# Graph layer with a selective scan on 50,000 nodes: the residual copied to the output by DMA, and the output's scatters turned into adding ones

## The chip, the cores and the metric

The kernel is one program on one NeuronCore of a Trainium2 chip. The metric is device time in microseconds (us) of one execution, from the first to the last instruction with what the launch adds around it. TensorE is called PE here, VectorE DVE, ScalarE ACT, GpSimd POOL and SyncE SP.

## What is computed

```python
edge_index = jnp.stack([src, dst])
h = jnp.maximum(_layernorm(x, axis=-1), 0.0)
x = x + _L0_gnn_ref(h, edge_index, edge_weight, node_vec, ...)

def _forward(x, edge_index, deg_noise, ...):                 # x is h here
    ...                                                       # proj, attention over 12,500 edges
    agg = jax.ops.segment_sum(proj[src] * attn[:, :, None], tgt, num_segments=n)
    h_local = _layer_norm(jax.nn.elu(agg + x + gat_b), ...)
    perm = jnp.argsort(deg + deg_noise, stable=True)
    y = _mamba(x[perm], ...)                                  # a scan over all nodes in sorted order
    h_attn = _layer_norm(x + y[inv], ...)
    gate = jax.nn.sigmoid(h_local @ wl.T + h_attn @ wg.T)
    h = gate * h_local + (1.0 - gate) * h_attn
    ff = jax.nn.relu(h @ ff1_w.T + ff1_b) @ ff2_w.T + ff2_b
    return _layer_norm(h + ff, ln2_g, ln2_b)
```

x has 50,000 rows of 256 fp32 (51.2 MB), and so has the output. The part that matters here is the last sum: the output row of a node is its row of x, plus the last layer norm times ln2_g, plus ln2_b.

## The kernel before, in words

**Preparation.** A first block of the program has two loops over the edges, each of NE = 49 iterations with two tiles of 128 edges. The first (names beginning ea_) gathers rows of x for the edges and projects them. The second (eb_), called the scatter loop here, adds the attention-weighted rows into a table in HBM, agg_table, with 50,176 rows of 260 fp32. An iteration i has two halves b. PE sums the rows of a tile that share a destination, ACT copies the sum to esum (L522, steps "sum0" and "sum1" of the semaphore eb_act), and POOL issues an accumulating indirect DMA (L424, compute_op=ALU.add). Before each one POOL waits until the one before it has landed, so all 98 scatters stand in one chain. ACT waits for the scatter of the same half one iteration back before it overwrites esum. DVE builds the indices and, between its steps, carries pieces of the sort that gives the node order perm: up to two compare-exchange stages in each of the first 44 iterations, and none in the last five. SP has nothing to do in this loop: its last work in the block is to fill agg_table with zeros (L352 to L355), long before.

**Main loop.** The sorted nodes are worked through in 98 chunks of 512. A chunk's period has 16 slots, and each engine has its program written out slot by slot. What an engine does beside the scan stands in tables of due slots (AT_POOL and the like, L902 to L909): an entry at places a step in slot at % 16, for a chunk that many periods off. The scan itself uses all slots: in slot s, DVE runs two scans over the product DB and the decays PSA (L1557), keeps the last column (L1561), and multiplies by CC (L1567). ACT writes PSA for the slot after (L1237); POOL writes DB = DXR * BB two slots ahead (L1092), over three buffers; SP loads DTR and DXR three slots ahead from rows kept in HBM (L1018).

POOL's order in the slots around the change, as its program has it (each slot begins with its DB product):

- slot 15: fg (L1111, OUT = OUT * ln2_g) and fo (L1119, OUT = OUT + XB), then four gathers from agg_table
- slot 1: dt1 and dtx1 (L1156, L1164)
- slot 3: out: the indices copied (L1126), then four indirect DMAs that write 128 rows of 1 KB each to the output (L1132)
- slot 6: loc (L1102), then xb (L1140, XB = x + ln2_b, from the gathered chunk X)
- slot 8: diff, then gx: four gathers of x for a later chunk (L1079), which waits for xb of three chunks back, as X has three buffers

A step of ACT, ap_f, writes OUT in slot 14 and waits for the output DMAs of the chunk before (L1248). At the very end POOL waits for all output DMAs (L1187).

Of the kernel before, what the change touches and what calls it, by code (L numbers as in the profile page):

```python
# [16 lines left out]
ALU = mybir.AluOpType  # L17
# [7 lines left out]
P = 128  # L25
D = 256
# [7 lines left out]
SUB = CH // P  # L34
# [58 lines left out]
def build(nc, a, out):  # L93
    N = a["x"].shape[0]
# [9 lines left out]
    with ExitStack() as ctx:  # L104
        ctx.enter_context(nc.allow_non_contiguous_dma(reason="vectors by channel, a few hundred words each"))

        def sb(name, shape, dt=F32, c=ctx):
            return c.enter_context(nc.sbuf_tensor(name, shape, dt))

        def sem(name):  # L110
            return ctx.enter_context(nc.semaphore(name))
# [3 lines left out]
        def alone(eng):  # L115


            eng.sem_inc(s_alone, 1)
# [27 lines left out]
        row_bc = sb("row_bc", [P, 2, D])  # L146
        LN2G, LN2B, GATB, FF2B = range(4)
# [4 lines left out]
        with p1:  # L152
# [64 lines left out]
            s_noise = sem("s_noise")  # L217
            s_table = sem("s_table")
            s_zero = sem("s_zero")
            s_const = sem("s_const")  # L220
            s_setup = sem("s_setup")
            s_prep_pe = sem("s_prep_pe")
# [22 lines left out]
            eb_act = Steps(sem("eb_act"), "sum0 sum1")  # L245

            NE = ET // 2
# [78 lines left out]
            @block.sync  # L326
            def _(sp):

                sp.wait_ge(s_const, C_DST)
                for tile, name in ((src_i, "src"), (dst_i, "dst")):  # L330
                    if full_e:
                        sp.dma_start(tile[0:full_e, :], a[name][0:full_e * ET].rearrange("(p t) -> p t", t=ET))\
                          .then_inc(s_edges, 16)
                    if rest_e:
                        sp.dma_start(tile[full_e:full_e + 1, 0:rest_e],
                                     a[name][full_e * ET:E].rearrange("(p t) -> p t", p=1)).then_inc(s_edges, 16)

                sp.wait_ge(s_const, C_ABLK)
                for h in range(NH):
                    rows_h = slice(h * FOUT % P, h * FOUT % P + FOUT)  # L340
                    for j, name in enumerate(("gat_a_src", "gat_a_tgt")):
                        sp.dma_start(a_blk[rows_h, h * FOUT // P, j, h:h + 1],
                                     a[name][h, :].rearrange("(f o) -> f o", o=1)).then_inc(s_weights, 16)

                sp.wait_ge(s_const, C_KEYS)
                sp.dma_start(KI[0:full_n, 0, 0, :], a["noise"][0:full_n * CH].rearrange("(p t) -> p t", t=CH))\
                  .then_inc(s_noise, 16)
                if rest_n:
                    sp.dma_start(KI[full_n:full_n + 1, 0, 0, 0:rest_n],
                                 a["noise"][full_n * CH:N].rearrange("(p t) -> p t", p=1)).then_inc(s_noise, 16)  # L350

                for i in range(0, table_len, zero_len):  # L352
                    m = min(zero_len, table_len - i)
                    sp.dma_start(table[:, i:i + m], zeros[:, 0:m]).then_inc(s_table, 16)
                sp.wait_ge(s_table, 16 * table_dmas)  # L355

            @block.gpsimd
            def _(pool):
# [471 lines left out]
        NG = D // DPG  # L830
# [7 lines left out]
        def group(s):  # L838
# [3 lines left out]
        X = sb("X", [P, 3, SUB, D])  # L842
# [22 lines left out]

        YV = sb("YV", [P, HALVES, CH])
        AG = sb("AG", [P, SUB, AW])
        XB = sb("XB", [P, SUB, D])
        F1 = sb("F1", [P, FF // P, CH])
        RS = sb("RS", [P, SUB, D])  # L870
        DIFF = RS[:, :, :].rearrange("p (h u) n -> p h (u n)", h=HALVES)
# [1 line left out]
        OUT = sb("OUT", [P, SUB, D])  # L873
# [17 lines left out]
        s_out = sem("s_out")  # L891
# [12 lines left out]
        AT_ACT = dict(ln_p=-17, ap_p=-16, h0T0=-14, h0T1=-14, xcp0=-12, xcp1=-12, z0=-11, z1=-11, silu=-9, rd=-8,  # L904
                      sp0=-7, sq0=-7, sp1=-5, sq1=-4, exp=15, ln_l=16, ap_l=17, hLT0=18, hLT1=18, ln_a=17, ap_a=17,
                      hAT0=19, hAT1=19, tanh=24, f0=25, f1=26, f2=26, f3=27, ln_f=29, ap_f=30)
        AT_POOL = dict(gx=-24, dt0=-6, dt1=1, ga=-1, loc=6, diff=24, xb=22, fg=31, fo=31, out=35, dtx0=-6, dtx1=1)
        AT_SP = dict(rd=-7, bc=-3, st0=-3, st1=4)
        AT_PE = dict(y0=4, y1=9, y2=13, y3=16, D0=2, D1=12)  # L909
        USES = dict(h0T0=(-14, 1), h0T1=(-14, 0), in0=(-13, 1), in1=(-12, 0), in2=(-11, 2), in3=(-11, 1), cv0=(-11,  # L910
# [24 lines left out]
        ])  # L935
        a_pool = Placed(sem, "a_pool", [
            (AT_POOL["loc"], "loc"), (AT_POOL["fg"], "fg"), (AT_POOL["fo"], "fo"), (AT_POOL["out"], "idx_o"),
            (AT_POOL["xb"], "xb"), (AT_POOL["diff"], "diff"), (AT_POOL["dt0"], "dt0"), (AT_POOL["dtx0"], "dtx0"),
            (AT_POOL["dt1"], "dt1"), (AT_POOL["dtx1"], "dtx1"), (AT_POOL["gx"], "idx"),
        ])  # L940
        a_pe = Placed(sem, "a_pe", [(USES[what][0], what) for what in uses])
# [41 lines left out]
        def due(at, s, on):  # L983

            return at % NG == s and -(at // NG) in on
# [77 lines left out]
        def _(pool):  # L1063
# [18 lines left out]
            def slot(c, m, s, on, was):  # L1082
# [32 lines left out]
                if due(at, s, on):  # L1115
                    cc = c - at // NG
                    a_pool.wait(pool, cc, "fg")
                    alone(pool)
                    a_pool.done(nc.gpsimd.tensor_tensor(OUT[:, :, :], OUT[:, :, :], XB[:, :, :], ALU.add), "fo")  # L1119
                at = AT_POOL["out"]  # L1120
                if due(at, s, on):
                    cc = c - at // NG
                    if not first(cc):
                        pool.wait_ge(s_out, cc * (16 * SUB))
                    alone(pool)
                    a_pool.done(nc.gpsimd.tensor_copy(idx_o[:, :].rearrange("p (s o) -> p s o", o=1),  # L1126
                                                      perm[:, :, bass.ds(cc, 1)]), "idx_o")
                    a_pool.wait(pool, cc, "fo")
                    a_pool.wait(pool, cc, "idx_o")
                    alone(pool)  # L1130
                    for t in range(SUB):
                        nc.gpsimd.indirect_dma_start(  # L1132
                            out, bass.IndirectOffsetOnAxis(idx_o[:, t:t + 1], 0), OUT[:, t, :], None,
                            bounds_check=N - 1, oob_is_err=False).then_inc(s_out, 16)
                at = AT_POOL["xb"]
                if due(at, s, on):
                    cc, mm = c - at // NG, m - at // NG
                    a_pool.wait(pool, cc - 1, "fo")
                    alone(pool)
                    a_pool.done(nc.gpsimd.tensor_tensor(XB[:, :, :], X[:, mm % 3, :, :],  # L1140
                                                        row_bc[:, LN2B, :].unsqueeze(1).broadcast_to([P, SUB, D]),
                                                        ALU.add), "xb")
                at = AT_POOL["diff"]
                if due(at, s, on):
                    cc = c - at // NG
# [21 lines left out]
                if due(at, s, on):  # L1167
                    cc, mm = c - at // NG, m - at // NG
                    a_dve.wait(pool, cc - 1, "st_p")
                    a_pool.wait(pool, cc - 3, "xb")  # L1170
                    alone(pool)
                    a_pool.done(nc.gpsimd.tensor_copy(idx[:, mm % 3, :].rearrange("p (s o) -> p s o", o=1),  # L1172
                                                      perm[:, :, bass.ds(cc, 1)]), "idx")
                    a_pool.wait(pool, cc, "idx")
                    alone(pool)
                    for t in range(SUB):
                        gather(X[:, mm % 3, t, :], a["x"], mm % 3, t).then_inc(s_x, 16)
# [491 lines left out]
```

## Time and profile before

| what | value |
|---|---|
| time, median of 3 runs | 9037.28 us (9018.91 to 9041.68) |
| the profiled execution | 9032.77 us |
| its span, first to last instruction | 9030.9 us |
| busy: DVE, PE, POOL, ACT | 90%, 80%, 76%, 69% of the span |
| DMA over the span | 1292 MB, 143 GB/s |
| HBM read, written | 1057 MB, 226 MB |

The profile is of one execution. Busy shares are of the whole span, in which the preparation (to about 998 us) and the main loop differ much. "Idle before" of a group of instructions is the time its engine stood still just ahead of them, with what ended it. On POOL, DMA_INDIRECT is the time in which POOL itself works on the issue of an indirect DMA; the transfer comes after.

### The profile page before, as it was taken

The numbers are of one execution on the slowest core, as the hardware profiler recorded it, in microseconds if no ns is written. First come the engines' busy times: TensorE is split into PE (matmuls) and PEld (weight loads), VectorE is DVE, ScalarE is ACT, GpSimd is POOL, SyncE is SP. The second block draws the span as 40 slices with busy tenths as digits, with TensorE's granted clock in tenths as the row PEclk, the third lists the DMA queues.
The fourth block names the chain that finished last, engine by engine and source line by source line (L and its number), as shares of the span: only waits on it lengthen the run. The fifth ranks groups of instructions, "written<-read, shape, count | busy, mean of one in ns | idle before, by whom it ended". The sixth has DMA issues, their size and how long they took to land. (4 is left out here: it accounts for less than half of the span.)

```text
span 9030.9 us, 126307 instructions
## 1 busy us (share of the span) xinstructions
PE 7206.2 (80%) x26004; PEld 3682.6 (41%) x26004; DVE 8145.9 (90%) x13369; ACT 6206.5 (69%) x11880; POOL 6874.0 (76%) x4252
## 2 busy tenths in 40 slices
PE   7933388888888888888888888888888888888886
PEld 4721144444444444444444444444444444444443
DVE  7889499999999999999999999999999999999996
ACT  3510277777777777777777777777777777777775
POOL 4623478888888888888888888888788888888885
PEclk8755699999999999999999999999999999999998
DMA  7222355555555555555555555555555555555553
GB/s 288 72 22 25 69 153 155 151 153 153 149 153 154 150 153 149 153 151 153 152 149 153 151 153 152 149 153 151 151 152 149 154 150 151 148 150 157 148 154 90
DMA packets 674961, 1292.35 MB, mean 143 GB/s; under 512 B 97886, under 2 KB 112243, under 8 KB 674064
## 3 DMA queue, kind: packets, MB, share of 16 engines
q1 hardware_dynamic: 584296, 1086.78, 41.5%
q0 software_dynamic: 79968, 193.14, 8.6%
q14 instruction: 641, 5.25, 0.2%
q8 instruction: 256, 4.19, 0.2%
q10 hardware_dynamic: 9800, 2.99, 0.1%
HBM read 1057.38 MB, written 225.79 MB: 142 GB/s over the span
## 5 line engine op out<-in xcount | busy, mean ns | idle before, releaser
L1092 POOL TENSOR_TENSOR DB<-DXR,BB 128x1024 f32<-128x1024 f32 x1568 | 3671.8, 2360 | 928.8 <-DMA DXR<-dx_rows 819.0
L1557 DVE TENSOR_TENSOR_SCAN HS<-PSA,last_h,DB 128x512 f32<-128x512 f32 x3136 | 3862.7, 1277 | 372.0 <-ACT PSA L1237 159.6
L1237 ACT ACTIVATE PSA<-DTR,a_rep 128x512 f32<-128x512 f32 x3136 | 2109.9, 688 | 1017.1 <-DVE HS L1557 951.4
L1567 DVE TENSOR_TENSOR GS<-HS,CC 128x1024 f32<-128x1024 f32 x1568 | 1908.9, 1217 | 0.9
L1483 PE MATMUL PSW<-HAT,ff_w 128*128 128x512 f32 x1568 | 809.0, 657 | 66.5 <-ACT F L1381 57.0
L1405 PE MATMUL PSY<-GS,sel_y 128*32 128x512 f32 x6272 | 805.9, 624 | 48.2 <-issue 26.5
L1504 PE MATMUL PSW<-ident,H 128*128 128x128 f32 x784 | 192.4, 427 | 683.9 <-ACT RS L1290 612.0
L1510 PE MATMUL PSW<-H0T,in_w 128*128 128x512 f32 x1568 | 727.8, 607 | 8.3 <-ACT H0T L1299 6.8
L1498 PE MATMUL PSW<-ff_w,F 128*128 128x256 f32 x3136 | 709.3, 379 | 0.0
L1516 PE MATMUL PSW<-XCP,conv_d 128*128 128x512 f32 x1568 | 689.3, 592 | 0.0
L1498 PEld LDWEIGHTS PSW<-ff_w,F 128*128 128x128 f32 x3136 | 580.9, 190 | 70.8
L1132 POOL DMA_INDIRECT out_x<-OUT,idx_o x392 | 393.1, 1003 | 197.4 <-issue 190.8
L1079 POOL DMA_INDIRECT X<-in_x,idx x392 | 402.7, 1027 | 180.4 <-POOL idx L1172 90.7
L1483 PEld LDWEIGHTS PSW<-HAT,ff_w 128*128 128x128 f32 x1568 | 301.1, 205 | 562.1 <-issue 380.6
L1079 POOL DMA_INDIRECT AG<-agg_table,idx x392 | 397.6, 1014 | 103.9 <-issue 81.1
L1504 PEld LDWEIGHTS PSW<-ident,H 128*128 128x128 f32 x784 | 153.6, 223 | 764.8 <-issue 699.3
L1516 PEld LDWEIGHTS PSW<-XCP,conv_d 128*128 128x128 f32 x1568 | 296.8, 189 | 376.4 <-issue 371.9
L1405 PEld LDWEIGHTS PSY<-GS,sel_y 128*32 128x32 f32 x6272 | 171.1, 113 | 682.9 <-issue 435.3
L1510 PEld LDWEIGHTS PSW<-H0T,in_w 128*128 128x128 f32 x1568 | 287.7, 194 | 385.3 <-issue 366.8
L424 POOL DMA_INDIRECT agg_table<-esum,eidx x98 | 163.6, 1669 | 360.9 <-ACT esum L522 199.7
L1452 PE MATMUL PSW<-out_w,YV 128*128 128x256 f32 x1568 | 379.2, 385 | 46.7 <-DVE YV L1575 46.6
L1457 PE MATMUL PSW<-bias,ones_b 96*128 96x512 bf16 x196 | 92.5, 472 | 383.0 <-ACT OUT L1251 379.5
(219 smaller groups left out, 14230.3 us busy)
## 6 DMA issues: line engine op xcount, KB each, us to landing
DTR<-dt_rows SPq DMA_DIRECT2D x1568, 256.0 KB, 3.7
DXR<-dx_rows SPq DMA_DIRECT2D x1568, 256.0 KB, 4.8
agg_table<-zeros SPq DMA_DIRECT2D x98, 520.0 KB
dt_rows<-DT SPq DMA_DIRECT2D x196, 256.0 KB, 3.1
dx_rows<-DTX SPq DMA_DIRECT2D x196, 256.0 KB, 3.4
BB<-bc_rows SPq DMA_DIRECT2D x196, 256.0 KB, 4.5
CC<-bc_rows SPq DMA_DIRECT2D x196, 256.0 KB, 5.2
X<-in_x,idx POOLq DMA_INDIRECT x392
```

Of the source, the lines that this page charges most:

```text
L1079: return nc.gpsimd.indirect_dma_start(dst, None, table, bass.IndirectOffsetOnAxis(idx[:, r, s:s + 1], 0), bounds_check=N - 1, oob_is_err=F ...
L1092: c_pool.done(nc.gpsimd.tensor_tensor(DB[:, db_at(m1, s1), :, :], DXR[:, s1 % LDR, :].unsqueeze(1).broadcast_to([P, QN, CH]), BB[:, m1 % 2 ...
L1132: nc.gpsimd.indirect_dma_start(out, bass.IndirectOffsetOnAxis(idx_o[:, t:t + 1], 0), OUT[:, t, :], None, bounds_check=N - 1, oob_is_err=Fa ...
L1237: c_act.done(nc.scalar.activation(PSA[:, q, :], DTR[:, s1 % LDR, :], ACT.Exp, scale=a_rep[:, q, group(s1):group(s1) + 1]), f"a{q}_{s1}")
L1405: last = nc.tensor.matmul(PSY[32 * t:32 * t + 32, :], sel_y[:, e, :], GS[:, gs_at(m, s), q, :], start=False, stop=(e == 1 and q == QN - 1))
L1452: last = nc.tensor.matmul(w[:, t % 2 * D:t % 2 * D + D], YV[:, k, t * P:(t + 1) * P], out_w[:, k, :], start=False, stop=(t % 2 == 1 and k ...
L1483: last = nc.tensor.matmul(w[:, :], ff1_w[:, k, h * P:(h + 1) * P], HAT[:, k, :], start=(k == 0), stop=(k == HALVES - 1))
L1498: last = nc.tensor.matmul(w[:, t % 2 * D:t % 2 * D + D], F1[:, k, t * P:(t + 1) * P], ff2_w[:, k, :], start=False, stop=(t % 2 == 1 and k ...
L1510: last = nc.tensor.matmul(w[:, :], in_w[:, k, h * P:(h + 1) * P], H0T[:, k, :], start=(k == 0), stop=(k == HALVES - 1))
L1516: last = nc.tensor.matmul(w[:, :], conv_d[:, h, k, :], XCP[:, h, k:k + CH], start=(k == 0), stop=(k == TAPS - 1))
L1557: c_dve.done(nc.vector.tensor_tensor_scan(HS[:, q, :], PSA[:, q, :], DB[:, db_at(m, s), q, :], last_h[:, group(s), q:q + 1], ALU.mult, ALU ...
L1567: c_dve.done(nc.vector.tensor_tensor(GS[:, gs_at(m, s), :, :], HS[:, :, :], CC[:, m % 2, :, :], ALU.mult), f"g{s}")
```

## The change

During the scatter loop SP copies x to the output, in 49 DMAs from HBM to HBM of 1,021 rows each (the last 992), one for each iteration, issued when that iteration's "sum1" is done; SP waits for all of them before it leaves the block. The output's DMAs in slot 3 get compute_op=ALU.add and add to the rows that lie there. So fo adds ln2_b alone, and the step xb with its buffer XB is gone. The gathers gx wait for ACT's step relu (three chunks back) in place of xb.

```diff
@@ sync, first block, after the zeros of agg_table
+                share = -(-N // NE)
+                for n in range(NE):
+                    eb_act.wait(sp, n, "sum1")
+                    rows_n = slice(n * share, min(N, (n + 1) * share))
+                    sp.dma_start(out[rows_n, :], a["x"][rows_n, :]).then_inc(s_base, 16)
+                sp.wait_ge(s_base, 16 * NE)
@@ tables
-        XB = sb("XB", [P, SUB, D])
-        AT_POOL = dict(gx=-24, dt0=-6, dt1=1, ga=-1, loc=6, diff=24, xb=22, fg=31, fo=31, out=35, dtx0=-6, dtx1=1)
+        AT_POOL = dict(gx=-24, dt0=-6, dt1=1, ga=-1, loc=6, diff=24, fg=31, fo=31, out=35, dtx0=-6, dtx1=1)
@@ gpsimd, fo
-                    a_pool.done(nc.gpsimd.tensor_tensor(OUT[:, :, :], OUT[:, :, :], XB[:, :, :], ALU.add), "fo")
+                    a_pool.done(nc.gpsimd.tensor_tensor(OUT[:, :, :], OUT[:, :, :],
+                                                        row_bc[:, LN2B, :].unsqueeze(1).broadcast_to([P, SUB, D]),
+                                                        ALU.add), "fo")
@@ gpsimd, out
-                            bounds_check=N - 1, oob_is_err=False).then_inc(s_out, 16)
-                at = AT_POOL["xb"]
-                if due(at, s, on):
-                    cc, mm = c - at // NG, m - at // NG
-                    a_pool.wait(pool, cc - 1, "fo")
-                    alone(pool)
-                    a_pool.done(nc.gpsimd.tensor_tensor(XB[:, :, :], X[:, mm % 3, :, :],
-                                                        row_bc[:, LN2B, :].unsqueeze(1).broadcast_to([P, SUB, D]),
-                                                        ALU.add), "xb")
+                            bounds_check=N - 1, oob_is_err=False, compute_op=ALU.add).then_inc(s_out, 16)
@@ gpsimd, gx
-                    a_pool.wait(pool, cc - 3, "xb")
+                    a_act.wait(pool, cc - 3, "relu")
```

## Rows read from the trace of the kernel before

**Rows 1.** Stretches: length, busy us of engines (count), clock, DMA busy share, GB/s.
```profile
0.00:300.00 300.00, 229.55 (x951) 155.81 (x952) 235.45 (x729) 115.36 (x273) 150.04 (x201) 0.85 0.65 236
...
474.00:940.00 466.00, 143.20 (x362) 84.31 (x363) 432.14 (x1384) 39.76 (x99) 146.55 (x87) 0.51 0.23 25
940.00:998.00 58.00, 12.64 (x30) 7.12 (x30) 8.52 (x41) 3.38 (x9) 17.01 (x11) 0.50 0.24 25
...
1069.00:8955.00 7886.00, 6606.83 (x23723) 3272.81 (x23723) 7315.77 (x10726) 5906.50 (x11178) 6423.89 (x3794) 0.92 0.53 151
```

The engines' columns are PE, PE's weight loads, DVE, ACT and POOL, in this order.

**Rows 2.** Page, groups of instructions: busy us, mean ns, idle before, releaser; DVE.
```profile
L1557 DVE TENSOR_TENSOR_SCAN HS<-PSA,last_h,DB 128x512 f32<-128x512 f32 x3136 | 3862.7, 1277 | 372.0 <-ACT PSA L1237 159.6
...
L1567 DVE TENSOR_TENSOR GS<-HS,CC 128x1024 f32<-128x1024 f32 x1568 | 1908.9, 1217 | 0.9
```

**Rows 3.** Waits, whole span: us in total, times, longest us.
```profile
POOL DB L1092 <- DMA DXR<-dx_rows: 819.0, 324, 10.0
...
DVE HS L1557 <- POOL DB L1092: 19.2, 17, 8.4
```

**Rows 4.** POOL's groups by line and form, whole span.
```profile
L1111 POOL TENSOR_TENSOR OUT<-OUT,row_bc 128x1024 f32<-128x1024 f32 x98 | 230.7, 2354 | 42.8 <-ACT OUT L1251 42.7
L1140 POOL TENSOR_TENSOR XB<-X,row_bc 128x1024 f32<-128x1024 f32 x98 | 230.6, 2353 | 0.0
...
L424 POOL DMA_INDIRECT agg_table<-esum,eidx x98 | 163.6, 1669 | 360.9 <-ACT esum L522 199.7 <-DMA agg_table<-esum,eidx 118.6 <-DVE same L793 15.1
```

**Rows 5.** Lines L1132 and L424: duration ns min/median/max; DMA from issue to landing.
```profile
L1132 POOL DMA_INDIRECT out_x<-OUT,idx_o x392: 967/989/1070, 1242.7 to 9020.5; - x196
...
L424 POOL DMA_INDIRECT agg_table<-esum,eidx x98: 1539/1616/2260, 474.2 to 988.2; - x98
...
DMA to landing us min/median/max: 3.7/3.9/5.1
```

**Rows 6.** Timeline, one period, POOL slots 3 to 7: start us, us [idle before].
```profile
5027.26 1.06 POOL L1132 DMA_INDIRECT out_x<-OUT,idx_o  x1 [0.90 <-issue]
...
5031.22 0.98 POOL L1132 DMA_INDIRECT out_x<-OUT,idx_o  x1 [0.30 <-issue]
5032.22 2.37 POOL L1092 TENSOR_TENSOR DB<-DXR,BB 128x1024 f32<-128x1024 f32 x1
5035.04 4.67 POOL L1092 TENSOR_TENSOR DB<-DXR,BB 128x1024 f32<-128x1024 f32 x2 [0.45 <-DMA DXR<-dx_rows]
...
5041.53 2.35 POOL L1140 TENSOR_TENSOR XB<-X,row_bc 128x1024 f32<-128x1024 f32 x1
5043.85 4.67 POOL L1092 TENSOR_TENSOR DB<-DXR,BB 128x1024 f32<-128x1024 f32 x2
```

**Rows 7.** Timeline, the same period, DVE's scans of slot 6.
```profile
5036.81 2.47 DVE L1557 TENSOR_TENSOR_SCAN HS<-PSA,last_h,DB 128x512 f32<-128x512 f32 x2 [0.21 <-DVE GS L1567]
```

**Rows 8.** Timeline, the same two instructions in the first of 88 periods.
```profile
1564.10 2.39 POOL L1092 TENSOR_TENSOR DB<-DXR,BB 128x1024 f32<-128x1024 f32 x1
...
1568.62 1.29 DVE L1557 TENSOR_TENSOR_SCAN HS<-PSA,last_h,DB 128x512 f32<-128x512 f32 x1 [0.21 <-DVE GS L1567]
```

**Rows 9.** Timeline, the same in the last of them (three products run together).
```profile
8588.61 6.97 POOL L1092 TENSOR_TENSOR DB<-DXR,BB 128x1024 f32<-128x1024 f32 x3
...
8592.72 1.29 DVE L1557 TENSOR_TENSOR_SCAN HS<-PSA,last_h,DB 128x512 f32<-128x512 f32 x1 [0.21 <-DVE GS L1567]
```

**Rows 10.** Timeline, end of the scatter loop, ACT and POOL.
```profile
973.61 1.55 POOL L424 DMA_INDIRECT agg_table<-esum,eidx  x1 [3.13 <-ACT esum L522]
...
977.46 0.38 ACT L522 COPY esum<-ps_M 128x260 f32<-128x260 f32 x1 [4.33 <-DMA agg_table<-esum,eidx]
978.31 1.55 POOL L424 DMA_INDIRECT agg_table<-esum,eidx  x1 [3.16 <-ACT esum L522]
...
988.17 1.55 POOL L424 DMA_INDIRECT agg_table<-esum,eidx  x1 [3.16 <-DMA agg_table<-esum,eidx]
```

**Rows 11.** Timeline, the last output DMA of the run.
```profile
9020.48 0.98 POOL L1132 DMA_INDIRECT out_x<-OUT,idx_o  x1 [0.30 <-issue]
```

More of the change, by code:

```diff
@@ L219, in build @@
             s_zero = sem("s_zero")
+            s_base = sem("s_base")
             s_const = sem("s_const")
@@ L937, in build @@
             (AT_POOL["loc"], "loc"), (AT_POOL["fg"], "fg"), (AT_POOL["fo"], "fo"), (AT_POOL["out"], "idx_o"),
-            (AT_POOL["xb"], "xb"), (AT_POOL["diff"], "diff"), (AT_POOL["dt0"], "dt0"), (AT_POOL["dtx0"], "dtx0"),
+            (AT_POOL["diff"], "diff"), (AT_POOL["dt0"], "dt0"), (AT_POOL["dtx0"], "dtx0"),
             (AT_POOL["dt1"], "dt1"), (AT_POOL["dtx1"], "dtx1"), (AT_POOL["gx"], "idx"),
```

## The prediction, made before the change was run

> **What bounds the kernel now.** I began with the stretches. In the main loop DVE is busy 7315.8 of 7886.0 us [rows 1]. These busy times are unions of records, and in the period that I followed instruction by instruction DVE has no pause longer than about 1 us; it is the bound there, with its scans and the product after them [rows 2]. POOL is at 6423.9 of 7886.0. The waits tell whether POOL ever holds DVE: 19.2 us in 17 cases over the whole run, while POOL itself waits 819.0 us for DXR loads [rows 3]. So work taken from POOL can return at most those 19.2 us, and work added to POOL costs nothing until it eats the lead that POOL has over DVE at that place. That lead is the number to look for, slot by slot.
>
> The preparation is different. In the scatter loop two things run nearly level. DVE, with the sort, is busy 432.1 of 466.0 us in its first part [rows 1]. The scatters are a chain: 98 of them from 474.2 to 988.2 us, one each 5.3 us [rows 5]. Where the sort has run out, one takes 4.7 us: 1.55 us of issue and 3.15 us until the landing releases the next [rows 10]. That is 9.4 us for an iteration of two, against a mean of 10.5. So most iterations have only about a microsecond of slack towards the chain, and the last five none. Here a slower DMA costs time directly.
>
> **The change, part by part.** *Taken off:* xb, 98 times 2.35 us of POOL [rows 4], in slot 6. It lies before the products of slots 9 and 10 [rows 6], and POOL is not what DVE waits for there. Worth 0, and at most the 19.2 us above. *fo* gets a broadcast operand in place of XB. fg has just this form and takes 2.354 us [rows 4], so 0. *gx* waits for relu, which ACT did long before xb would have been due: 0. The three buffers of X and the slot of gx stay, so no gather starts earlier.
>
> *Output DMAs that add.* The main loop has no adding DMA, but the scatter loop has: its issue takes POOL 1.54 to 2.26 us, median 1.616, and 1.55 in the quiet end, against 0.989 for a plain one to the output [rows 5, 10]. I take 0.58 us more for each, between quiet end and median: 4 x 0.58 = 2.3 us in slot 3 of each period. Bounds: nothing, if the main loop's form is issued as cheaply as the plain one, and 4 x 0.68 = 2.7 us by the mean of 1669 ns that these issues take over the whole loop, beside the sort [rows 4].
>
> Who is behind these DMAs on POOL? The product for slot 6. In the period shown it starts the moment the fourth issue ends, and is ready at 5034.59; DVE starts that slot's scans at 5036.81 [rows 6, 7]. The lead is 2.2 us. The same subtraction gives 2.1 us in the first and 1.8 in the last [rows 8, 9] of 88 periods (6 to 93 of 98). Their mean is 2.0 us, and the least is 0.30, which I take as the time of the hand-over itself. So a delay of 2.3 us leaves DVE waiting 2.3 + 0.3 - lead wherever that is positive: on the mean over the 88 leads 0.72 us, a little above 0.6 because periods with a large lead give nothing back. The next products are safe: POOL then waited 0.45 us for DXR and now will not, and slots 7 and 8 have mean leads of 3.3 and 5.0 us by the same subtraction. From slot 7 on POOL is level again, as xb's 2.35 us are gone: the removed work pays the added, but after the place where it hurts. ACT's wait ahead of slot 9 doesn't absorb the stall, as ACT itself is released by DVE's scans. The sum is 98 x 0.72 = 70 us; bounds 0 and, with 2.7 us, about 105.
>
> The adding DMAs also load the DMA engines. In 940 to 998 us, with 11 such scatters and little else, the share is 0.24 [rows 1]: 0.24 x 58 / 11 = 1.3 us of every engine for one, so 5 us in each period of 7886 / 98 = 80.5 us, at most 0.06 on top of 0.53. The loads that land meanwhile are late by a microsecond or two at most; DXR of slot 7 is the nearest, and the late product covers it. I take 0, at most 15 us.
>
> *The copy.* 49 DMAs of 1.046 MB in the scatter loop. SP is idle there, so its waits hold up nobody: it waits on "sum1", and nothing is queued behind but further copies. What they meet is the DMA engines. While the zeros and weights move, 236 GB/s at a share of 0.65 [rows 1] are 22.7 GB/s for each busy engine of 16. If a copy is spread over all 16, each engine has 65.3 KB, or 2.9 us, and all 49 take 141 us of every engine within 514: there is bandwidth for it. But the scatter is latency-bound. "sum1" of an iteration ends at 977.46 + 0.38 = 977.84, and POOL issues the next scatter at 978.31 [rows 10]: copy and scatter start together each time, and the scatter's eight rows per engine come behind the copy's share. From nothing, if the engines interleave finely, to the whole 2.9 us; I take 2.0, as the copy is ahead by under a microsecond. One scatter in two is hit.
>
> By the Trainium skill, DMA: Bandwidth & Descriptors, section on queues, rings and completion order, an engine turns from one queue to the next only when a packet is through. If the copy's share is one such packet, the delay is nearer to the full 2.9 us and the sum of this part up to 142 us; no row here shows a packet of that size beside a scatter.
>
> With 2.0 us the chain takes 11.4 us per iteration. If it were alone, 49 x 11.4 = 559 us, 45 more than 514; if nothing absorbed any of it, 98 more. Iterations in which the sort's longer pieces hold DVE absorb theirs, the five last none. I take the middle, 70 us; bounds 0 and 49 x 2.9 = 142. The last copy is issued with the last pair of scatters and lands with them, so the wait on s_base adds 0.
>
> *The end.* The last four output DMAs [rows 11] are 2.3 us longer in issue and land a little later: 3 us.
>
> **Sum.** 70 + 70 + 3 = 143 us on the profiled execution's 9032.8 us gives 9176; the median of the runs is 4.5 us above that execution, so 9180 us, 1.6% more. Little of the change can pay it back.
>
> **Rivals.**
>
> *One DMA engine for the copy.* A copy's 1,021 rows may not be dealt out over the 16 engines. On one, a DMA takes 1.046 MB / 22.7 GB/s = 46 us, 49 of them 2257 us; begun at about 478 they end near 2735, and SP's wait keeps the main loop back from 998 to there: 10,775 us. Against it: every large transfer seen so far reaches high rates; for it, 1,021 is prime, so the rows can't be dealt out evenly. The Trainium skill, DMA: Bandwidth & Descriptors, on why a DMA increments its semaphore by 16, says that the number of engines is the largest one up to 16 that divides the slowest dimension, which would be one here unless software recuts the contiguous run first. No transfer of before goes from HBM to HBM, so rows don't decide it.
>
> *No slower: POOL's relief is what counts.* If an adding issue costs POOL under about 0.42 us more than a plain one in the main loop (4 x 0.42 = 1.7, the mean lead less the hand-over), slot 6 mostly holds, and POOL, lighter by 2.35 us, ends its part of the 19.2 us of waits; with copies that slip past the scatters the time is 9037 - 19 = 9018 to 9037 us. Against it: no adding issue in the trace is under 0.55 us more.
>
> *Only one of the two costs.* Copies hidden, main loop as forecast: 9110. Or scatters delayed and slot 6 holding: 9107.
>
> **How the numbers follow.** A difference of 0.3%, 27 us, is about what a measurement can tell from none. Both costs: 0.60. Only one, still slower by over 27 us: 0.14. Nothing measurable: 0.12. Faster by more than 27 us: 0.05, though by the waits it could hardly be. One engine: 0.09. So slower 0.83, same 0.12, faster 0.05. The bounds add up to 9037 + 0 and 9037 + 105 + 15 + 142 + 3 = 9302. The range 9055 to 9300 holds both-cost and one-cost cases and leaves out the one-engine case, the faster one and most of "nothing".
>
> **What would show it.** In the profile after: L1132 near 1.57 us; a wait of DVE's scans for POOL's DB of about 70 us, all in slot 6; periods of 81.2 in place of 80.5 us; POOL's busy time about level. In the scatter loop: L424's landing up to 5 to 6 us in one half and 3.9 in the other, and the last scatter near 1058 in place of 988.2. A copy that lands in 3 to 5 us is on all engines; one of 40 us or more, with SP waiting past 1,000 us, is the one-engine case. A DVE that shows no wait for DB, or a scatter chain that ends before 1,000 us, makes the forecast wrong.

## The result, and the profile of the changed kernel

The changed kernel takes 9158.28 us (median of 4 runs, 9142.81 to 9168.34), beside 9036.05 us for the kernel before in the same comparison: a ratio of 1.0137, with a 95% interval of 1.0117 to 1.0157. It is slower by 122 us. The profiled execution took 9161.26 us, its span is 9159.5 us, 128.6 more than before. All line numbers past the new loop are a few higher: L424 is now L432, L1092 is L1099, L1132 is L1141, L1557 is L1558.

The stretches come first (length, busy us of PE, PE's weight loads, DVE, ACT and POOL, clock, DMA share, GB/s); they answer to [rows 1]:

```profile
0.00:300.00 300.00, 229.96 (x940) 156.75 (x940) 232.36 (x720) 112.57 (x266) 151.13 (x198) 0.84 0.64 235
477.60:1055.00 577.40, 160.24 (x392) 88.90 (x392) 440.73 (x1424) 42.65 (x108) 174.82 (x98) 0.51 0.47 111
1137.00:9085.00 7948.00, 6652.93 (x23725) 3288.63 (x23726) 7317.65 (x10727) 5907.09 (x11179) 6419.21 (x3697) 0.91 0.55 150
```

The second line is the scatter loop, cut from its first scatter to its last, the third the main loop from its first scan to its last. Cut in the same way, the kernel before has:

```profile
474.20:988.20 514.00, 155.84 (x392) 91.43 (x392) 440.47 (x1424) 43.14 (x108) 162.05 (x98) 0.51 0.24 26
1069.50:8956.70 7887.20, 6608.05 (x23727) 3273.52 (x23728) 7317.47 (x10727) 5907.50 (x11179) 6424.49 (x3794) 0.92 0.53 151
```

So the loss has two halves. The scatter loop is 63.4 us longer, and its first scatter comes 3.4 us later; the main loop is 60.8 us longer. Between them and behind the last scan the two executions differ by under 1 us. In both loops DVE is busy for the same time as before (440.7 against 440.5 us, 7317.7 against 7317.5): it does no more work, it waits. The DMA share of the scatter loop doubles, to 0.47 only: bandwidth isn't used up.

Next, the issues and their landing, two lines each of the tiles out_x and esum (duration ns min/median/max, first and last start), which answer to [rows 5]:

```profile
L1141 POOL DMA_INDIRECT out_x<-OUT,idx_o x392: 1540/1561/1671, 1309.5 to 9150.2; - x196
L362 SPq DMA_DIRECT2D out_x<-in_x x49: 509/509/610, 477.3 to 1048.0; - x49
...
DMA to landing us min/median/max: 5.0/5.5/6.9
```

```profile
L432 POOL DMA_INDIRECT agg_table<-esum,eidx x98: 1547/1651/4099, 477.6 to 1055.0; - x98
...
DMA to landing us min/median/max: 3.7/5.3/6.6
```

An adding DMA to the output keeps POOL 1.56 us instead of 0.99. A copy of 1.05 MB lands 5.5 us after its issue, so it runs on all the engines. The scatters' minimum is as before, but their median went from 3.9 to 5.3 us: a part of them, not all, is late. Then the waits (us in total, times, longest), which answer to [rows 3]:

```profile
POOL DB L1099 <- DMA DXR<-dx_rows: 888.3, 291, 9.8
...
DVE HS L1558 <- POOL DB L1099: 78.1, 85, 8.2
```

DVE's wait for POOL's product has grown from 19.2 us in 17 cases to 78.1 in 85, nearly one in each of the 98 periods. The timeline shows where, POOL ahead of slot 6 first and then DVE (start us, us, and the idle time before with its releaser), to be read against [rows 6, 7]:

```profile
5210.53 1.64 POOL L1141 DMA_INDIRECT out_x<-OUT,idx_o  x1 [0.91 <-issue]
5212.47 1.56 POOL L1141 DMA_INDIRECT out_x<-OUT,idx_o  x1 [0.30 <-DVE HS L1558]
5214.34 1.54 POOL L1141 DMA_INDIRECT out_x<-OUT,idx_o  x1 [0.31 <-issue]
5216.19 1.54 POOL L1141 DMA_INDIRECT out_x<-OUT,idx_o  x1 [0.30 <-issue]
5217.19 5.24 POOL L1099 TENSOR_TENSOR DB<-DXR,BB 128x1024 f32<-128x1024 f32 x2
```

```profile
5217.53 1.21 DVE L1568 TENSOR_TENSOR GS<-HS,CC 128x1024 f32<-128x1024 f32 x1
5220.42 2.46 DVE L1558 TENSOR_TENSOR_SCAN HS<-PSA,last_h,DB 128x512 f32<-128x512 f32 x2 [1.68 <-POOL DB L1099]
```

The fourth issue ends at 5217.73, one product takes 2.35 us from there, which is 5220.08, and the scans begin at 5220.42. The lead of 2.2 us is gone, and DVE stood 1.68 us. (The product's record begins before the issue's record ends. I read that as records that overlap, as the two products end 4.70 us, twice 2.35, after the issue does.)

Last, the end of the scatter loop, POOL and then SP, against [rows 10]:

```profile
1036.84 1.55 POOL L432 DMA_INDIRECT agg_table<-esum,eidx  x1 [3.28 <-ACT esum L530]
1043.81 1.55 POOL L432 DMA_INDIRECT agg_table<-esum,eidx  x1 [5.42 <-ACT esum L530]
1048.80 1.55 POOL L432 DMA_INDIRECT agg_table<-esum,eidx  x1 [3.45 <-ACT esum L530]
1054.97 1.55 POOL L432 DMA_INDIRECT agg_table<-esum,eidx  x1 [4.62 <-DMA agg_table<-esum,eidx]
```

```profile
1036.39 12.16 SPq L362 DMA_DIRECT2D out_x<-in_x  x2
```

The copy is issued at 1036.39, 0.45 us ahead of the scatter at 1036.84. That scatter's successor comes 6.97 us later, the next one 4.99 us. Over the loop the median interval after a scatter with a copy beside it is 6.79 us (4.87 before), after the other 4.86.

### The profile page after: what moved, and what is told of

Same layout as the page of the kernel before. It is cut to its first block and busy times, and to the rows that moved or that the text cites. A ratio compares the mean times of both kernels' runs of the same rounds, so it can differ in the third digit from the quotient of the medians.

```text
span 9159.5 us, 126056 instructions
## 1 busy us (share of the span) xinstructions
PE 7260.8 (79%) x26004; PEld 3700.2 (40%) x26004; DVE 8147.2 (89%) x13369; ACT 6206.1 (68%) x11880; POOL 6888.9 (75%) x4154
## 5 line engine op out<-in xcount | busy, mean ns | idle before, releaser
L1099 POOL TENSOR_TENSOR DB<-DXR,BB 128x1024 f32<-128x1024 f32 x1568 | 3768.3, 2515 | 1003.0 <-DMA DXR<-dx_rows 888.3
L1558 DVE TENSOR_TENSOR_SCAN HS<-PSA,last_h,DB 128x512 f32<-128x512 f32 x3136 | 3863.2, 1278 | 418.1 <-ACT PSA L1238 161.6
L1141 POOL DMA_INDIRECT out_x<-OUT,idx_o x392 | 618.0, 1577 | 182.9 <-issue 176.7
L432 POOL DMA_INDIRECT agg_table<-esum,eidx x98 | 176.3, 1799 | 411.5 <-ACT esum L530 312.9
```

Of the source, the lines that this page charges most:

```text
L1099: c_pool.done(nc.gpsimd.tensor_tensor(DB[:, db_at(m1, s1), :, :], DXR[:, s1 % LDR, :].unsqueeze(1).broadcast_to([P, QN, CH]), BB[:, m1 % 2 ...
L1141: nc.gpsimd.indirect_dma_start(out, bass.IndirectOffsetOnAxis(idx_o[:, t:t + 1], 0), OUT[:, t, :], None, bounds_check=N - 1, oob_is_err=Fa ...
L1558: c_dve.done(nc.vector.tensor_tensor_scan(HS[:, q, :], PSA[:, q, :], DB[:, db_at(m, s), q, :], last_h[:, group(s), q:q + 1], ALU.mult, ALU ...
```

## The experiments

Two theories stood at the start. By the first, each of the two new things costs its own 60 to 70 us, the copy by delaying one scatter in two and the adding issues by making the product of slot 6 late. By the second, only one of them counts, or DMA load in general does. Each kernel below is compared with the kernel before on the same chip: that took 9040.01 us beside the two halves, the kernel without xb and the one with the DMAs in slot 6; 9028.22 beside the split DMAs, the early copies and the 4 KB and 1 KB pieces; 9028.96 beside the rest. Numbers of the scatter loop and of the main loop are of one profiled execution each.

### The two halves apart

Only the copy, in the kernel before:

```diff
+                for n in range(NE):
+                    eb_act.wait(sp, n, "sum1")
+                    ...
+                    sp.dma_start(out[rows_n, :], a["x"][rows_n, :]).then_inc(s_base, 16)
+                sp.wait_ge(s_base, 16 * NE)
```

> The kernel before with the 49 copies of x to the output alone; XB, xb and the plain output DMAs stay and overwrite the copied rows. My theory (a copy's packets stand ahead of one scatter in two): first half of an iteration's scatters 1.9 us longer, the last scatter of the loop near 1052 us in place of 988, the main loop as before (7887 us from first to last scan), about 9100 us in all. Rival (the copies are hidden and the whole loss is in the main loop): last scatter at 988 us and 9036 us. Rival (the copied pages or the extra HBM traffic slow the main loop too): more than 9100 us.

Only the other half, the changed kernel without its copies:

```diff
-                    sp.dma_start(out[rows_n, :], a["x"][rows_n, :]).then_inc(s_base, 16)
```

> The changed kernel without the copies: the residual x is left out of the output, whose DMAs add to whatever lies there. My theory (an adding issue takes POOL 0.57 us more, four of them ahead of the product of slot 6): last scatter at 988 us as before, main loop 61 us longer than before (7948 us from first to last scan), DVE's waits for DB near 78 us in place of 19, about 9098 us in all. Rival (the copies cause the loss of the main loop as well, by what they leave behind in HBM or in the queues): main loop near 7887 us, 9036 us in all.

The copy alone took 9111.16 us, ratio 1.0081 [1.0064, 1.0097], 71 us more. The other half alone took 9096.5 us, ratio 1.0062 [1.0045, 1.0079], 56 us more. Together 127 us, beside 122 for the whole change: within the intervals the two costs add up. Each sits where it was looked for. With the copy alone, the scatters (first line) spread from 514.0 to 584.1 us, and DVE's wait for DB (last line) is at its old size:

```profile
L432 POOL DMA_INDIRECT agg_table<-esum,eidx x98: 1539/1678/3904, 482.3 to 1066.4; - x98
...
DMA to landing us min/median/max: 3.8/5.5/7.0
...
DVE HS L1565 <- POOL DB L1100: 17.8, 12, 8.1
```

The last scatter came 14 us later than the 1052 us expected. The first one is 8 us later than before, and the loop took 584.1 us, 7 more than the 577.4 of the changed kernel: by so much do two single profiles with the same copies differ.

Without the copy it is the other way round: scatters from 474.5 to 989.5, landing median 3.9, and

```profile
DVE HS L1551 <- POOL DB L1092: 83.4, 98, 8.5
```

Slots 5 to 6, from scan to scan, were 4.51 us there against 4.04 before.

### What the removed work was worth

No copies, plain output DMAs, but xb and its wait gone as in the change:

```diff
-                            bounds_check=N - 1, oob_is_err=False, compute_op=ALU.add).then_inc(s_out, 16)
+                            bounds_check=N - 1, oob_is_err=False).then_inc(s_out, 16)
```

> The changed kernel without the copies and with plain output DMAs: the residual x is left out of the output. It is the kernel before less xb alone, with fo's new operand. My theory (POOL's 2.35 us in slot 6 were not what DVE waits for): the same time as before within 0.3%, 9018 to 9040 us. Rival (the removed step returns time, and the change's loss is larger than it looks): below 9010 us, with DVE's 19 us of waits for DB gone and more.

9029.43 us in 10 runs, ratio 0.9991 [0.9981, 1.0001]; the main loop takes 7893.7 us (7887.2 before), and DVE's wait for DB is as it was:

```profile
DVE HS L1551 <- POOL DB L1092: 19.5, 20, 8.5
```

Taking 231 us of busy time off POOL is worth nothing that can be measured; the lower end of the interval would allow 17 us. This is the ceiling of the idea: however cheap copy and adding are made, they can't return more than this.

### Another place for the adding DMAs

If slot 6 pays because its product stands behind the four issues, another place might not. First the slot from which xb was taken:

```diff
-        AT_POOL = dict(..., fg=31, fo=31, out=35, dtx0=-6, dtx1=1)
+        AT_POOL = dict(..., fg=31, fo=31, out=38, dtx0=-6, dtx1=1)
```

> The changed kernel with the output's DMAs in slot 6 in place of 3, so that the products of slots 6, 7 and 8 come first and POOL reaches slot 9 no later than now. My theory (the loss of the main loop is that one late product in slot 6): DVE's waits for DB fall below 20 us, the main loop is back near 7887 us, and only the copies' 65 us stay: about 9100 us. Rival (the adding DMAs cost by their load on the DMA engines, wherever they stand): main loop still near 7948 us, 9158 us.

The time is 600 us above that expectation: 9716.81 us, ratio 1.0753 [1.0735, 1.0771], main loop 8510.8 us. The waits of this kernel:

```profile
POOL DB L1099 <- DMA DXR<-dx_rows: 1358.4, 317, 10.7
DVE HS L1558 <- POOL DB L1099: 379.4, 104, 9.1
...
DVE PSW L1635 <- ACT SP_R L1228: 237.4, 186, 32.1
```

and its timeline in one period, POOL, then DVE:

```profile
5217.91 4.67 POOL L1099 TENSOR_TENSOR DB<-DXR,BB 128x1024 f32<-128x1024 f32 x2 [6.57 <-DMA DXR<-dx_rows]
...
5225.46 1.63 POOL L1141 DMA_INDIRECT out_x<-OUT,idx_o  x1 [0.89 <-issue]
...
5231.14 1.55 POOL L1141 DMA_INDIRECT out_x<-OUT,idx_o  x1 [0.30 <-issue]
5232.15 5.23 POOL L1099 TENSOR_TENSOR DB<-DXR,BB 128x1024 f32<-128x1024 f32 x2
```

```profile
5235.38 2.47 DVE L1558 TENSOR_TENSOR_SCAN HS<-PSA,last_h,DB 128x512 f32<-128x512 f32 x2 [3.77 <-POOL DB L1099]
```

POOL stands 6.57 us for the load of DXR, with the DMAs still ahead of it; when they come, they delay a product that has no lead left, and DVE stands 3.77 us. In slot 3 the same issues run while that load is on its way, so a part of them is free. What the expectation left out is the wait that stands just ahead of that place on POOL. DVE's waits for DB have grown by 360 of the 624 us; its waits for SP_R have grown by 154, and its busy time in the main loop by 140 (7458.0 us). These other parts weren't traced back to their cause.

Then the gentler edit: two of the four in slot 3, two one slot later.

```diff
-                    for t in range(SUB):
+                    for t in range(2):
                         ...
+                if due(at + 1, s, on):
+                    for t in range(2, SUB):
+                        ...
```

> The changed kernel with two of the four output DMAs in slot 3 and two in slot 4, behind the product for slot 6. After the run in slot 6, which showed that work placed behind POOL's wait for DXR is not hidden: my theory (the loss of the main loop is one product, that of slot 6, which stands behind 4 x 0.57 us more of issue): that product is ready 1.5 us earlier than before the change, slot 7's with some 1.4 us of lead, DVE's waits for DB fall from 78 to about 20 us, first to last scan takes 7887 to 7895 us, the copies' 65 us stay: about 9100 us. Rival (the adding DMAs cost by the DMA engines' time or by making POOL's products slower): 7945 us and 9158 us again.

9094.39 us, ratio 1.0073 [1.0056, 1.009]. The main loop is 7890.8 us, 4 us from its length before the change; slots 5 to 6 take 4.00 us, and the wait for DB is nearly back at its old size:

```profile
DVE HS L1563 <- POOL DB L1099: 23.3, 29, 8.5
```

The scatter loop still has its 577.3 us. So the main loop's cost is the four issues standing together ahead of one product; their DMA load, unchanged here, costs 4 us at most.

### Another place for the copies

The same number of copies, but in the first loop over the edges, in the changed kernel:

```diff
-                    eb_act.wait(sp, n, "sum1")
+                    ea_proj.wait(sp, n, "proj1")
```

> The changed kernel with the copies issued in the first edge loop (a copy for each iteration once proj1 is done), where only gathers of x run that are issued ahead of their use. My theory (a copy hurts only because a scatter that another waits for stands behind it): last scatter of the scatter loop near 990 us, about 9095 us in all, the main loop's 61 us staying. Rival (51 MB of copying takes its time wherever it stands): the first loop is 40 to 100 us longer and the whole stays at 9158 us.

9106.74 us, ratio 1.0092 [1.0075, 1.0109]. The scatters run from 482.2 to 996.9, 514.7 us, and land in 3.9 us again:

```profile
L432 POOL DMA_INDIRECT agg_table<-esum,eidx x98: 1539/1640/2284, 482.2 to 996.9; - x98
```

The scatter loop's loss is gone, though the same 49 copies and the wait on s_base are still there. The time is 12 us above the 9095 expected, and the first scatter comes 8 us later than before. Both edits in one kernel leave neither cost:

> The changed kernel with both remedies: copies in the first edge loop, two output DMAs in slot 3 and two in slot 4. Theory (two separate costs and no third): first to last scan in 7887 to 7893 us, scatter loop 515 us long as before, in all within 20 us above the kernel before, which leaves the copies' load on the first loop. Rival (the two interact, or the adding DMAs have a cost of their own): 40 us or more above it.

9047.23 us in 10 runs, ratio 1.002 [1.001, 1.003]: scatters 514.6 us, main loop 7887.3 us, and

```profile
DVE HS L1563 <- POOL DB L1099: 21.6, 26, 8.1
```

Some 18 us stay, in the profiled execution 11.3, of which 10.9 lie ahead of the first scatter (485.1 against 474.2). Whether the copies in the first loop cost these 11 us stays open: where the first loop is untouched, the first scatter came anywhere between 461.7 and 482.3 in single profiles. Without both costs, the kernel is still not faster than before.

### How a copy holds a scatter up

In the packet records of the changed kernel a copy is 16 packets of 65,344 bytes, one for each engine, of 3.1 us (21 GB/s). If the scatter is late because such a packet can't be interrupted, smaller ones should free it. Copy alone again, cut to pieces of 4 KB (16 per engine), then to rows of 1 KB (64 per engine, 1,024 rows a copy):

```diff
-                    sp.dma_start(out[rows_n, :], a["x"][rows_n, :]).then_inc(s_base, 16)
+                    sp.dma_start(out[rows_n, :], a["x"][rows_n, :], max_dma_last_dim=4096).then_inc(s_base, 16)
```

> The kernel before with the copies alone, each of them cut into descriptors of 4,084 bytes (16 for each engine) in place of one of 65,344. Packet theory (a DMA engine finishes the packet at hand before it turns to the other queue): the scatter's eight packets on an engine now take turns with the copy's, so it waits for about as many small packets, 8 x 0.2 = 1.6 us at most, down from 1.9; last scatter at 1030 to 1050 us. Rival (the delay comes from the copy's total bytes, whatever their form): unchanged, 1052 to 1066 us.

```diff
-                share = -(-N // NE)
+                share = 1024
...
+                    sp.dma_start(..., max_dma_last_dim=1024).then_inc(s_base, 16)
```

> As the run with 4 KB descriptors, now with 1,024 bytes each (64 for each engine; the copies have 1,024 rows in place of 1,021). Packet theory: eight turns behind packets of some 0.07 us are 0.5 us, but the copy lasts longer, 4 to 5 us, and reaches into the second scatter as well: 0.5 to 1.2 us per iteration in place of 1.9, last scatter at 1000 to 1035 us. Rival (total bytes): unchanged, 1052 to 1066 us.

4 KB: 9116.0 us, ratio 1.0098 [1.0081, 1.0115], scatters 606.2 us long. 1 KB: 9096.32 us, ratio 1.0078 [1.0061, 1.0095], scatters 576.0 us.

```profile
L432 POOL DMA_INDIRECT agg_table<-esum,eidx x98: 1544/1671/3872, 461.7 to 1067.9; - x98
...
L432 POOL DMA_INDIRECT agg_table<-esum,eidx x98: 1540/1602/3843, 462.2 to 1038.2; - x98
```

Both expectations spoke of the last scatter and took the first near 482 us; it came 20 us earlier in both, so the lengths are to be compared. The packet theory gave 548 to 568 us for 4 KB and 518 to 553 for 1 KB, its rival 570 to 584. With 1 KB the rival holds; 606.2 us with 4 KB is outside both, and why 4 KB pieces are the slowest stays open. So a single piece (one packet record) is not what holds a scatter up: at 1 KB a scatter with a copy still takes 6.81 us to the next, as with one piece per engine (6.79). Whether an engine takes many pieces as one unit is another question, for which the copy's size has to change.

So next a copy twice as large in every second iteration, still in pieces of 1 KB, and one half as large beside every scatter, in one piece per engine:

```diff
-                share = -(-N // NE)
+                share = 2048
-                for n in range(NE):
-                    eb_act.wait(sp, n, "sum1")
+                for n in range(NE // 2 + 1):
+                    eb_act.wait(sp, 2 * n, "sum1")
```

> The kernel before with 25 copies of 2,048 rows in descriptors of 1,024 bytes, 128 for each engine, one in every second iteration. Theory after the runs with 4 KB and 1 KB (an engine works off the whole share of the copy issued first, and only then the scatter's rows): the scatter behind a copy waits about 3.9 us longer than with 1,024 rows, some 5.5 us, and lands 9 to 10 us after its issue; the loop from first to last scatter takes 620 to 650 us. Packet theory (turns, once more than 64 descriptors stand there): the scatter waits no longer than behind 1,024 rows, about 2 us, and the rest falls on the next one.

```diff
-                share = -(-N // NE)
+                share = -(-N // (2 * NE))
-                for n in range(NE):
-                    eb_act.wait(sp, n, "sum1")
+                for n in range(2 * NE):
+                    eb_act.wait(sp, n // 2, f"sum{n % 2}")
```

> The kernel before with 98 copies of 511 rows, one ahead of each scatter, in place of 49 ahead of every second one. First-come theory: a share now ends about 1.9 us after its first packet, near 2.8 us after the scatter's issue, where its own first rows would start at 2.3: each scatter is 0.3 to 0.6 us later instead of each second one 1.9, and the loop from first to last scatter takes 535 to 560 us in place of 577 to 584. Rival (total bytes): still 577 to 584.

Halves: 9075.03 us (one run), scatters 560.8 us, just above the 535 to 560 expected, each landing in 4.7 us at the median, 0.8 later than without copies. Doubles: 9106.76 us (one run), scatters 596.0 us, less than the 620 to 650 expected, with 9.26 us to the next after a scatter beside a copy, 4.4 us more than without: between the 5.5 of the first theory and the 2 of its rival. The packet records, worked out as the starts of the 128 rows of a scatter and the last start of a packet of the copy, in us after the scatter's issue (one scatter of each kernel):

```
copy of            rows of the scatter        last packet of the copy
none (before)      2.3 to 3.6                 -
64 x 1 KB          3.8 to 5.6                 5.0
16 x 4 KB          4.3 to 5.7                 4.9
128 x 1 KB         5.3 to 7.3                 8.6
```

The medians over all scatters beside a copy are close to these: 3.8 to 5.4, 4.1 to 5.6 and 5.2 to 7.8 us, and 2.2 to 3.5 without a copy. With the whole share in one piece, as in the changed kernel, the rows come at 3.8 to 5.4 us, and most of the copy's pieces run from 0.9 to 4.0.

With up to 64 packets for an engine, the scatter's rows come when the copy's are nearly through, whatever their size: with 64 x 1 KB, 81% of the copy's packets have started before the first row does and 99% before the middle one (medians). With 128 they don't wait for all, and the two shares are 64% and 75%: in the scatter shown they begin at 5.3 us, 1.5 us later than with 64, while the copy goes on to 8.6 (in three others they began at 5.2 to 6.5 and the copy ended at 8.5 to 9.7). This fits an engine that first finishes what it has taken in of the copy and shares only what is behind that. This reading agrees with all the sizes tried, but no run shows what sets how much is taken in.

### A copy on one engine

The rival with the largest price needs rows that can't be joined into one run. Copy alone, 252 of 256 columns, so that the last four columns of x are not copied:

```diff
-                    sp.dma_start(out[rows_n, :], a["x"][rows_n, :]).then_inc(s_base, 16)
+                    sp.dma_start(out[rows_n, 0:252], a["x"][rows_n, 0:252]).then_inc(s_base, 16)
```

> The kernel before with the copies alone, of 252 of each row's 256 columns, so that the 1,021 rows can't be joined into one run (the output DMAs overwrite them all later). It is the rival of the prediction by itself. If a copy then goes over one engine: 1,021 packets of 50 ns, some 51 us a copy, the last of 49 lands near 2975 us, SP keeps the main loop back until then, about 11,000 us in all. If rows are dealt out over 16 engines whatever their count: copies of 5 to 7 us and 9110 us.

10674.14 us (one run). The copies' issues (durations in ns), and a stretch in which the main loop should long be running:

```profile
L362 SPq DMA_DIRECT2D out_x<-in_x x49: 759/43287/48881, 475.4 to 2582.6; - x49
```

```profile
1100.00:2500.00 1400.00, 18.34 (x42) 10.06 (x42) 14.26 (x73) 4.89 (x13) 22.14 (x15) 0.50 0.08 25
```

Each copy holds one engine for 44 us (50,000 rows from 476.9 to 2633.6 us; 1,021 packets of 46 ns each, of which one starts every 42 ns), SP's issue waits 43 us at a time, and the DMA share is 0.08, about one engine in 16. The first scan comes at 2705.8 us. So the rival's mechanism exists, at nearly its price of 10,775 us. What keeps the change out of it is that its rows are full and follow one another: in the changed kernel the 1,021 rows went out as one run in 16 pieces. The scatter beside such a copy is also late (7.4 us from one to the next, and 726.5 us for the loop). In one that was looked at, eight rows are behind, the number that falls on one engine: they start at 4.9 to 5.9 us after the issue, the other 120 at 2.1 to 3.4, and the scatter lands only with its last row.

## Why the prediction was right

**The sum.** 9180 us was forecast, 9158 measured, and the case of both costs is what happened. The profiled span grew by 128.6 us where the sum had 143: 61 of 70 in the main loop, 63 of 70 in the scatter loop, 0 of 3 at the end, and 3 in a later first scatter that the sum didn't have.

**The bound.** That work taken from POOL returns at most the 19.2 us of DVE's waits held: it returned nothing measurable (0.9991 with the interval up to 1.0001), and DVE's busy time in the main loop stayed at 7317.7 us. Removing xb, the broadcast in fo and the wait for relu cost and gave 0, as forecast.

**The adding issues.** 0.58 us more each was forecast and 0.57 measured (medians 1561 and 989 ns). The place, slot 6, was right. The size of the stall was not: 0.72 us per period was forecast. From the scans of slot 5 to those of slot 6 it is 0.49 us more (4.04 to 4.52), 47 us over 98 periods. Another 0.10 us per period shows between slots 12 and 13 and 0.05 between slots 10 and 11, and these weren't in the sum at all. They are also there in the kernel that adds without copies (0.08 and 0.04). DVE's wait for ACT's SP_R has grown as well, from 83.8 us over the run to this:

```profile
DVE PSW L1635 <- ACT SP_R L1228: 98.5, 136, 32.0
```

That makes 61 us in place of 70: one term too large by 23 us, and some 14 us that were missing.

Why 0.49 and not 0.72 can be read from the traces. The forecast delayed the product by the same 2.3 us in all periods. But the time from the first of the four issues to the end of the last grew from 5.13 to 7.22 us in the mean, by 2.1. In the kernel before, POOL stands 2.1 us in place of 0.3 between the first and the second issue in 10 of the 98 periods, every ninth one, as in this one:

```profile
6156.83 1.06 POOL L1132 DMA_INDIRECT out_x<-OUT,idx_o  x1 [0.92 <-issue]
6160.03 1.00 POOL L1132 DMA_INDIRECT out_x<-OUT,idx_o  x1 [2.14 <-issue]
...
6166.30 2.46 DVE L1557 TENSOR_TENSOR_SCAN HS<-PSA,last_h,DB 128x512 f32<-128x512 f32 x2 [0.70 <-POOL DB L1092]
```

The five shortest leads, the 0.30 among them, are in such periods. With adding DMAs this pause is in no period, so just there the product is delayed by about 0.5 us and not 2.3. The forecast's own formula, with each period's own growth in place of 2.3 us, gives 0.55 us; with the 0.06 us that POOL is further ahead in slot 5 it gives 0.46, beside 0.49 measured. What makes the pause, and why the adding DMAs don't have it, no run shows.

**The copies.** 2.0 us of delay for one scatter in two was forecast, 1.92 measured (4.87 to 6.79). The other scatter wasn't late. 49 x 1.92 = 94 us if nothing were absorbed; the loop grew by 63.4, where the forecast took 70. That 70 was the middle between 45 and 98, without a reason for the middle, so its nearness is in part luck. The step behind it, that most iterations have about a microsecond of slack, was wrong: it came from the mean of 10.5 us, and the median iteration before takes 9.9. In the traces 38 of the 48 intervals from one iteration to the next grew, by 2.0 us in the mean, so they paid the whole delay. The other ten, which took 11.6 to 14.1 us before, became 0.9 to 2.4 us shorter, 10.5 to 12.3. DVE does the same work in the loop (440.7 against 440.5 us); that the sort's long pieces move into the time the other iterations have gained is the likely reading, not tried. The last scatter was forecast near 1058 and came at 1055.0, 3.4 of it from a later first scatter, which is within what single profiles differ by. The copies landed in 5.5 us, a little above the 3 to 5 forecast, with 3.1 us per engine's share against 2.9.

**The weighed page.** By the Trainium skill, DMA: Bandwidth & Descriptors, section on queues, rings and completion order, an engine turns to another queue only between packets, and a packet there holds several descriptors, with 64 as the ceiling. The prediction took the copy's share as one such packet for the case of the full 2.9 us; 1.92 was measured. The trace agrees with the share going ahead as a whole: on most engines it ends about 4.0 us after the scatter's issue, the rows begin at 3.8 to 5.4, and without a copy at 2.2 to 3.5. That nearly a whole share of 16 or 64 descriptors goes ahead, as in the two experiments with cut copies, agrees with that rule too; what the one-engine copy shows, where rows and the copy's packets of 46 ns take turns one by one, every 0.14 us, doesn't look like turns of 64, or of many. This point stays open.

**The terms taken as nothing.** The DMA load of the adding DMAs: under 4 us in the split kernel, which has all of it. The end: 3 us were forecast and 0.2 measured (from the last scan to the end 74.3 us against 74.1). The wait on s_base added under 1 us.

**The rivals.** *POOL's relief* had a price of up to 19 us in its favour; the kernel without xb still has its 19.5 us of waits for DB, so they don't come from xb. *Only one cost* was refuted by the two halves. *One engine* was right in its mechanism and didn't apply to rows that can be joined. By the Trainium skill, DMA: Bandwidth & Descriptors, section on why a DMA increments its semaphore by 16, the engine count is the largest one up to 16 that divides the slowest dimension, unless software cuts the contiguous run anew; both cases now have a row (44 us a copy on one engine, 5.5 us to landing on 16), and the trace agrees.

## What to carry to other kernels

A DMA that is free by bandwidth (a share of 0.47) can still cost time, here 1.9 us for each copy, wherever a chain of small DMAs waits for each landing: look for the intervals of that chain, and put bulk copies where no such chain runs. Work that moves onto an engine with slack, even in exchange for as much work taken off it, is paid at the first product behind it whose lead is shorter than the added time; splitting it over two slots made that cost vanish here, and moving it behind a wait for a load made it ten times as large. And before trading, measure the removal alone: here it was worth nothing that could be measured (17 us at most), so no form of the trade could win much.

## What the runs showed of the hardware that was not expected

Cutting a copy into 1 KB pieces doesn't let a scatter in any earlier (6.81 us to the next, against 6.79 with 65,344-byte packets), and 4 KB pieces made it later (7.34 us). Of the sizes tried, only with 128 pieces per engine did the scatter's rows go in between well before the copy's end. Where between 64 and 128 that begins, and what sets it, these runs don't say.

The plain output DMAs had a pause of some 2 us on POOL between the first and second issue in every ninth period, in all eight kernels here with plain ones. None of the six with adding DMAs had it there. So of two forms of a DMA the one that is cheaper to issue was not cheaper by the same amount each time.

SP's issue of a DMA normally takes 0.51 us, but with copies of 1,021 rows on one engine its median was 43.3 us: the queue pushes back on the engine that issues.
